# Placing ten small SBUF tensors last in a gated cross-attention and feed-forward kernel

## The chip, the cores and the metric

The kernel runs on one core of a Trainium2 chip. The metric is the device time of one execution in microseconds, as the median of several. All arithmetic is in float32 or in float32r, a form of float32 that TensorE multiplies in one pass at lower precision.

## The reference

There are 32 batches of 128 tokens with 128 features, and a context of the same shape. Cut to what matters:

```python
x = x + tanh(g_xattn) * xattn(layernorm(x), ctx, Wq, Wk, Wv, Wo, bo, mask)
x = x + tanh(g_ffn) * ffn(layernorm(x), W_fc, ..., W_proj, ...)
# xattn: 16 heads of 64; q from x, k and v from ctx
dots = einsum('bhid,bhjd->bhij', q, k) * 64 ** -0.5   # mask, then causal
out = einsum('bhij,bhjd->bhid', softmax(dots), v) @ Wo + bo
# ffn: weights are fake-quantised to 8 bits and get a rank-16 addition
h = gelu(x @ (Wq_fc + 2 * B @ A).T + b_fc)            # 128 -> 512
y = h @ (Wq_proj + 2 * B @ A).T + b_proj              # 512 -> 128
```

## The kernel before, in words

Everything stays in SBUF: X and the context CT are loaded once, X is updated in place and stored in groups of four batches.

**Split projections.** Where precision matters, a float32 operand is split into a high half (rounded to float32r) and a low half (the rest). A product is then three float32r matmuls, high by high, high by low and low by high (`split3`, lines 767 to 770). Query and key projections take columns of `Wq_hi`, `Wq_lo`, `Wk_hi`, `Wk_lo` as the stationary operand and stream 256 columns of `tT_hi`, `tT_lo`, the transposed inputs of a pair of batches (`project_qk`). The value projection has it the other way: `tT_hi`, `tT_lo` are stationary and 512 columns of `Wv_hi`, `Wv_lo` stream (`project_v`). In the feed-forward part the up projection (`ups`) has columns of `W1_hi`, `W1_lo` stationary and streams 512 columns of `tT_hi`, `tT_lo`.

**fp32 matmuls.** Four other kinds run in plain float32 over 128 columns: scores (line 822, both operands in `qk`), attention on values (855, `v` and `probT`), the output projection (867, `headT` stationary, `Wo_sb` streaming) and the down projection (1028, the hidden layer in `v` stationary, `W2T` streaming). Transposes (837, 776, 997) stream `ident`.

**Order.** Each engine's program is written out by hand, batch by batch, in `slot(i, c)`; slots 2 to 13 are a loop of three rounds with a body of four. In a slot TensorE does, in this order: the scores of batch b, transposes of the probabilities of b - 1, the output projection of b - 2, two more groups of transposes, the jobs, and attention on values of b - 1. The jobs of a full slot are a quarter of the projections for a pair ahead: two of query and key (six matmuls each), one of value (three), two of query and key, one of value: 30 split matmuls. VectorE adds the mask and takes the row minima (`rowmin`), ScalarE takes the exponentials (reading `rowmin`, writing `rowsum`), VectorE inverts the sums (`invsum`) and POOL multiplies. Semaphores alone hold the engines together.

**Start.** Six loads on ScalarE's queue (the factors of the rank-16 additions second, then Wq) and the others on SyncE's queue come first; the weights are loaded into `prob` and `probT` as scratch and split from there.

**Placement.** `sb(name, shape)` (line 60) asks for an SBUF tensor in each partition right behind the one before it, starting at a multiple of 32 bytes. So the order of the declarations is the order of the addresses, the same in all partitions. `X` itself starts at 128 modulo 512. The declarations stand at lines 66 to 107.

Of the kernel before, what the change touches and what calls it, by code (L numbers as in the profile page):

```python
# [7 lines left out]
F32R = mybir.dt.float32r  # L8
# [4 lines left out]
P = 128  # L13
BATCHES, HEADS, DH = 32, 16, 64
INNER = HEADS * DH
FF, RANK = 512, 16
CHUNKS = FF // P
FEATS = INNER // P
# [38 lines left out]
def build(nc, x, ctx, mask, g_xattn, g_ffn, Wq, Wk, Wv, Wo, bo, W_fc, b_fc, W_proj, b_proj, lora, out):  # L57
    st = ExitStack()
    with st:
        def sb(name, shape, dt=F32):  # L60
            return st.enter_context(nc.sbuf_tensor(name, shape, dt))
# [15 lines left out]
        prob = sb("prob", [P, 2, HEADS, P])  # L77
        probT = sb("probT", [P, HEADS, P])
        headT = sb("headT", [P, FEATS * P])
        rowmin = sb("rowmin", [P, 2, HEADS])  # L80
        rowsum = sb("rowsum", [P, 2, HEADS])
        invsum = sb("invsum", [P, 2, HEADS])
# [1 line left out]
        meanvar = sb("meanvar", [P, 4, 2])  # L84
        rstd = sb("rstd", [P, 4])
        power = sb("power", [P, 4])
        Wq_hi = sb("Wq_hi", [P, INNER], F32R)
        Wq_lo = sb("Wq_lo", [P, INNER], F32R)
        Wk_hi = sb("Wk_hi", [P, INNER], F32R)
        Wk_lo = sb("Wk_lo", [P, INNER], F32R)  # L90
        Wv_hi = sb("Wv_hi", [P, INNER], F32R)
        Wv_lo = sb("Wv_lo", [P, INNER], F32R)
        Wo_sb = sb("Wo_sb", [P, FEATS, P])
        gates = sb("gates", [P, 2])
        gbias = sb("gbias", [P, 2, P])
        Wf = sb("Wf", [P, 2, FF])
        Wt = sb("Wt", [P, 2, FF])
        W1_hi = sb("W1_hi", [P, FF], F32R)
        W1_lo = sb("W1_lo", [P, FF], F32R)
        W2T = sb("W2T", [P, CHUNKS, P])  # L100
        bfc = sb("bfc", [P, CHUNKS])
        factors = sb("factors", [RANK, 2 * (P + FF)])
        Wl = sb("Wl", [P, 2, FF])
        wabs = sb("wabs", [P, 2])
        wmax = sb("wmax", [2, 1])
        wrow = sb("wrow", [2, P])
        wscale = sb("wscale", [P, 4])

        Afc, BfcT = factors[:, 0:P], factors[:, P:P + FF]
# [99 lines left out]
        def _(pool):  # L209
# [107 lines left out]
            def weight_2():  # L317
                pool.wait_ge(wprep, 14)
                pool.tensor_tensor(W2T[:, :, :].rearrange("p c d -> p (c d)"), Wt[:, 1, :],
                                   gates[:, 1:2].to_broadcast([P, FF]), ALU.mult).then_inc(w12_ready, 1)  # L320
# [445 lines left out]
        def _(pe):  # L766
# [247 lines left out]
            def downs(c):  # L1014
# [5 lines left out]
                for t in range(4):  # L1020
# [6 lines left out]
                    for f in range(CHUNKS):  # L1027
                        m = pe.matmul(dst, hid[:, c % 2, f, t * P:t * P + P], W2T[:, f, :],  # L1028
                                      start=(f == 0), stop=(f == CHUNKS - 1))
# [64 lines left out]
```

## Time and profile before

| | us |
|---|---|
| time, median of 3 runs | 453.17 (452.2 to 453.99) |
| profiled execution, its own time | 453.68 |
| its span, first to last instruction | 451.9 |
| TensorE busy | 442.4 (98%) |
| VectorE busy | 342.3 (76%) |
| ScalarE busy | 330.1 (73%) |
| POOL busy | 198.8 (44%) |

The span is that of one profiled execution, and the 1.8 us between it and that execution's own time lie around the first and last instruction. Busy time of TensorE is time in which at least one matmul is in flight; the duration of a single matmul overlaps those of its neighbours, so a row's mean duration is longer than the distance between two starts. PE is TensorE's matmul, PEld its weight load, DVE VectorE, ACT ScalarE, SP SyncE.

### The profile page before, as it was taken

What the parts mean: (1) busy time and instruction counts of PE and PEld (TensorE: products, weight loads), DVE (VectorE), ACT (ScalarE), POOL (GpSimd) and SP (SyncE); (2) the same over time, 40 slices, a digit from 0 to 9 for tenths busy, and PEclk for the clock granted to TensorE, in tenths of its full rate; (3) what the DMA queues carried; (4) which work ended last, traced back from release to release, by engine and by line L of the source; (5) the groups of instructions that cost most, each with busy time, mean ns of one, the idle gap of its engine ahead of it and who ended that gap; (6) DMA issues with size and microseconds to landing.
All of it is one profiled execution on the core that took longest, in us unless ns stands there. A gap on an engine that the chain in (4) does not pass through costs nothing.

```text
span 451.9 us, 13485 instructions
## 1 busy us (share of the span) xinstructions
PE 442.4 (98%) x4472; PEld 409.1 (91%) x4472; DVE 342.3 (76%) x1681; ACT 330.1 (73%) x1280; POOL 198.8 (44%) x221
## 2 busy tenths in 40 slices
PE   6989999999999999999999999999999999999997
PEld 5879999999999999999999999999999998899897
DVE  3878878878787878788878787878879889745541
ACT  4698777777777778888877777877777778645531
POOL 2465454435453535353544444464545445413420
PEclk9899999999999999999999999999999999999999
DMA  6910000000000000000000000000000000001101
GB/s 212 396 65 2 1 4 1 1 0 0 0 0 0 0 0 1 2 1 2 2 2 1 3 1 2 2 1 2 1 3 2 2 2 2 1 0 48 43 30 71
DMA packets 4548, 10.31 MB, mean 23 GB/s; under 512 B 896, under 2 KB 1920, under 8 KB 4240
## 3 DMA queue, kind: packets, MB, share of 16 engines
q1 hardware_dynamic: 3744, 8.39, 4.9%
q10 hardware_dynamic: 752, 1.26, 0.8%
q8 instruction: 28, 0.46, 0.4%
q14 instruction: 24, 0.20, 0.1%
HBM read 7.56 MB, written 2.10 MB: 21 GB/s over the span
## 4 chain that ended last, share of the span: by engine, by line
PE 93%; DVE 2%; DMA 2%; issue 1%; POOL 1%; ACTq 0%; ACT 0%; POOLq 0%; DVEq 0%
PE A L822 13%; PE O L855 13%; PE T L837 13%; PE O L867 12%; PE A L768 11%; PE A L770 11%; PE A L769 11%; PE T L1028 6%; DMA prob<-in_L_xattn_Wq 2%; DVE prob L517 1%; POOL prob L236 1%; PE A L776 1%; PE O L997 1%; DVE v L492 1%; PE O L918 0%
## 5 line engine op out<-in xcount | busy, mean ns | idle before, releaser
L236 POOL TENSOR_TENSOR prob<-prob,invsum 128x512 f32<-128x512 f32 x128 | 134.7, 1056 | 191.6 <-DVE invsum L525 191.6
L366 ACT ACTIVATE prob<-prob,rowmin 128x128 f32<-128x128 f32 x512 | 198.4, 396 | 0.0
L517 DVE CUSTOM_DVE_ANT_0 prob<-A,bias 128x128 f32<-128x128 f32 x512 | 113.1, 286 | 17.8 <-PE A L822 17.2
L366 ACT ACTIVATION_READ_ACCUMULATOR prob<-prob,rowmin 128x1 f32 x512 | 100.2, 196 | 0.0
L375 ACT ACTIVATE probT<-T 128x512 f32<-128x512 f32 x64 | 37.7, 589 | 78.1 <-PE T L837 78.0
L837 PE MATMUL T<-ident,prob 128*128 128x128 f32 x512 | 68.8, 276 | 1.1 <-POOL prob L236 1.0
L822 PE MATMUL A<-qk 64*128 64x128 f32 x1024 | 66.0, 278 | 1.4 <-ACT qk L360 0.7
L822 PEld LDWEIGHTS A<-qk 64*128 64x128 f32 x1024 | 59.7, 188 | 7.0 <-issue 5.1
L360 ACT ACTIVATE qk<-A 128x512 f32<-128x512 f32 x120 | 64.3, 586 | 1.0 <-PE A L770 0.6
L855 PEld LDWEIGHTS O<-probT,v 128*64 128x64 f32 x1024 | 55.2, 137 | 9.6 <-issue 8.9
L855 PE MATMUL O<-probT,v 128*64 128x128 f32 x1024 | 63.2, 276 | 0.4 <-DVE tT_lo L712 0.4
L867 PE MATMUL O<-Wo_sb,headT 128*128 128x128 f32 x512 | 62.9, 275 | 0.0
L837 PEld LDWEIGHTS T<-ident,prob 128*128 128x128 f32 x512 | 56.4, 141 | 5.7 <-POOL prob L236 1.8
L492 DVE COPY v<-A 128x512 f32<-128x512 f32 x62 | 42.5, 686 | 24.9 <-PE A L770 23.9
L867 PEld LDWEIGHTS O<-Wo_sb,headT 128*128 128x128 f32 x512 | 60.0, 192 | 0.1
L538 DVE COPY headT<-O 128x512 f32<-128x512 f32 x64 | 43.8, 690 | 11.0 <-PE O L855 9.9
L531 DVE COPY probT<-T 128x512 f32<-128x512 f32 x64 | 43.6, 681 | 2.3 <-PE T L837 2.3
L517 DVE DVE_READ_ACCUMULATOR2_ANT rowmin<- 128x1 f32 x512 | 42.6, 83 | 0.0
L443 ACT ACTIVATE v<-A,bfc 128x512 f32<-128x512 f32 x32 | 21.7, 689 | 22.3 <-PE A L770 22.1
L768 PE MATMUL A<-tT_hi,Wq_hi 128*128 128x256 f32 x120 | 35.9, 300 | 0.0
L768 PE MATMUL A<-tT_hi,Wk_hi 128*128 128x256 f32 x120 | 33.4, 279 | 0.0
L769 PE MATMUL A<-tT_lo,Wq_hi 128*128 128x256 f32 x120 | 33.4, 278 | 0.0
(163 smaller groups left out, 735.9 us busy)
## 6 DMA issues: line engine op xcount, KB each, us to landing
CT<-in_ctx SPq DMA_DIRECT2D x1, 1792.0 KB, 11.5
out<-X SPq DMA_DIRECT2D x7, 256.0 KB, 2.0
X<-in_x SPq DMA_DIRECT2D x1, 1664.0 KB, 15.5
prob<-in_L_xattn_Wk SPq DMA_DIRECT2D x2, 256.0 KB, 4.8
prob<-in_L_xattn_Wq ACTq DMA_DIRECT2D x2, 256.0 KB, 7.8
Wo_sb<-in_L_xattn_Wo SPq DMA_DIRECT2D x1, 512.0 KB, 12.1
maskb<-in_mask_BxS_bf SPq DMA_DIRECT2D x1, 448.0 KB, 15.9
CT<-in_ctx SPq DMA_DIRECT2D x2, 128.0 KB, 5.5
```

The lines of the kernel that those rows point to most:

```text
L236: pool.tensor_tensor(pr, pr, invsum[:, c % 2, 4 * g:4 * g + 4].unsqueeze(2) .to_broadcast([P, 4, P]), ALU.mult).then_inc(prob_done, 1)
L360: act.activation(qk[:, c % 2, j], bank[:, :].rearrange("p (a t) -> p a t", a=2), ACT.Copy).then_inc(qk_out, 1)
L366: e = act.activation(prob[:, c % 2, h, :], prob[:, c % 2, h, :], ACT.Exp, bias=rowmin[:, c % 2, h:h + 1], scale=-1.0, accum_out=rowsum[:, ...
L492: dve.tensor_copy(v[:, c % 2, w // 2, 512 * (w % 2):512 * (w % 2) + 512], bank[:, :])\
L517: m = dve.tensor_tensor_reduce(prob[:, c % 2, h, :], A[g][:, n * P:n * P + P], bias[:, c % 2, :], 1.0, FMAX, ALU.add, ALU.min, rowmin[:, c ...
L768: pe.matmul(dst, w_hi, m_hi, start=True, stop=False)
L769: pe.matmul(dst, w_hi, m_lo, start=False, stop=False)
L770: return pe.matmul(dst, w_lo, m_hi, start=False, stop=True)
L822: m = pe.matmul(A[2 * (j // 4) + e][:, j % 4 * P:j % 4 * P + P], qk[rows, par, j, 0, q], qk[rows, par, j, 1, q], start=True, stop=True)
L837: t = pe.transpose(T[g % 2][:, n * P:n * P + P], prob[:, c % 2, 4 * g + n, :], ident[:, :])
L855: m = pe.matmul(O[j // 4][DH * e:DH * e + DH, j % 4 * P:j % 4 * P + P], v[:, par, r, col:col + DH], probT[:, place(j, e), :], start=True, ...
L867: m = pe.matmul(O0[:, 0:P], headT[:, j * P:j * P + P], Wo_sb[:, j, :], start=(j == 0), stop=(j == FEATS - 1))
```

## The change

The seven tensors of row statistics, which stood between `headT` and `Wq_hi`, and `gates`, `bfc`, `wabs`, `wmax`, which stood among the weights, are now declared behind all others, with `wscale` last as before. `wrow`, 512 bytes, stays ahead of them. Shapes, instructions, waits and loads are the same.

```diff
         headT = sb("headT", [P, FEATS * P])
+        Wq_hi = sb("Wq_hi", [P, INNER], F32R)
+        Wq_lo = sb("Wq_lo", [P, INNER], F32R)
+        Wk_hi = sb("Wk_hi", [P, INNER], F32R)
+        Wk_lo = sb("Wk_lo", [P, INNER], F32R)
+        Wv_hi = sb("Wv_hi", [P, INNER], F32R)
+        Wv_lo = sb("Wv_lo", [P, INNER], F32R)
+        Wo_sb = sb("Wo_sb", [P, FEATS, P])
+        gbias = sb("gbias", [P, 2, P])
+        Wf = sb("Wf", [P, 2, FF])
+        Wt = sb("Wt", [P, 2, FF])
+        W1_hi = sb("W1_hi", [P, FF], F32R)
+        W1_lo = sb("W1_lo", [P, FF], F32R)
+        W2T = sb("W2T", [P, CHUNKS, P])
+        factors = sb("factors", [RANK, 2 * (P + FF)])
+        Wl = sb("Wl", [P, 2, FF])
+        wrow = sb("wrow", [2, P])
+
         rowmin = sb("rowmin", [P, 2, HEADS])
         rowsum = sb("rowsum", [P, 2, HEADS])
         invsum = sb("invsum", [P, 2, HEADS])
...
         meanvar = sb("meanvar", [P, 4, 2])
         rstd = sb("rstd", [P, 4])
         power = sb("power", [P, 4])
-        Wq_hi = sb("Wq_hi", [P, INNER], F32R)
...
-        Wo_sb = sb("Wo_sb", [P, FEATS, P])
         gates = sb("gates", [P, 2])
-        gbias = sb("gbias", [P, 2, P])
...
-        W2T = sb("W2T", [P, CHUNKS, P])
         bfc = sb("bfc", [P, CHUNKS])
-        factors = sb("factors", [RANK, 2 * (P + FF)])
-        Wl = sb("Wl", [P, 2, FF])
         wabs = sb("wabs", [P, 2])
         wmax = sb("wmax", [2, 1])
-        wrow = sb("wrow", [2, P])
         wscale = sb("wscale", [P, 4])
```

## Rows read from the trace of the kernel before

**Rows 1.** The page: busy us of each engine, and the chain's shares by line.
```profile
PE 442.4 (98%) x4472; PEld 409.1 (91%) x4472; DVE 342.3 (76%) x1681; ACT 330.1 (73%) x1280; POOL 198.8 (44%) x221
...
PE A L822 13%; PE O L855 13%; PE T L837 13%; PE O L867 12%; PE A L768 11%; PE A L770 11%; PE A L769 11%; PE T L1028 6%; DMA prob<-in_L_xattn_Wq 2%; DVE prob L517 1%; POOL prob L236 1%; PE A L776 1%; PE O L997 1%; DVE v L492 1%; PE O L918 0%
```
**Rows 2.** Stretches: us, busy us of PE, PEld, DVE, ACT, POOL, then clock, DMA.
```profile
200.00:370.00 170.00, 170.00 (x1846) 158.24 (x1844) 140.48 (x709) 132.83 (x550) 82.29 (x90) 1.00 0.01 2
```
**Rows 3.** Waits of ScalarE: line, for what, us in total, times, longest.
```profile
ACT probT L375 <- PE T L837: 78.0, 32, 2.6
```
**Rows 4.** A fast slot's jobs: one group of 210.62 to 211.31 us, then timeline (start, duration us).
```profile
L768 PE MATMUL A<-tT_hi,Wq_hi 128*128 128x256 f32 x1 | 0.3, 276 | 0.0
...
210.63 0.28 PE L768 MATMUL A<-tT_hi,Wq_hi 128*128 128x256 f32 x1
...
211.20 0.28 PE L770 MATMUL A<-tT_hi,Wk_lo 128*128 128x256 f32 x1
211.31 0.39 PE L768 MATMUL A<-Wv_hi,tT_hi 128*128 128x512 f32 x1
211.54 0.39 PE L769 MATMUL A<-Wv_lo,tT_hi 128*128 128x512 f32 x1
```
**Rows 5.** Timeline: one run of scores, cut off at 215.0 and at 215.5 us.
```profile
213.99 1.27 PE L822 MATMUL A<-qk 64*128 64x128 f32 x18
...
213.99 1.72 PE L822 MATMUL A<-qk 64*128 64x128 f32 x26
```
**Rows 6.** Groups of TensorE by line and shape: busy us, mean ns, idle before.
```profile
L768 PE MATMUL A<-tT_hi,Wk_hi 128*128 128x256 f32 x120 | 33.4, 279 | 0.0
L769 PE MATMUL A<-tT_lo,Wq_hi 128*128 128x256 f32 x120 | 33.4, 278 | 0.0
...
L768 PE MATMUL A<-Wv_hi,tT_hi 128*128 128x512 f32 x62 | 24.6, 396 | 0.0
L770 PE MATMUL A<-Wv_hi,tT_lo 128*128 128x512 f32 x62 | 24.5, 396 | 0.0
L769 PE MATMUL A<-Wv_lo,tT_hi 128*128 128x512 f32 x62 | 24.3, 392 | 0.0
...
L769 PE MATMUL A<-tT_lo,W_hi 128*128 128x512 f32 x32 | 12.7, 396 | 0.0
L770 PE MATMUL A<-tT_hi,W_lo 128*128 128x512 f32 x32 | 12.6, 394 | 0.0
```
**Rows 7.** Output and down projection: duration ns min/median/max, first and last start.
```profile
L867 PE MATMUL O<-Wo_sb,headT x512: 272/275/275, 39.4 to 400.9; 128*128 128x128 f32 x171
...
L1028 PE MATMUL T<-W2T,v x256: 271/275/275, 401.4 to 448.9; 128*128 128x128 f32 x128
```
**Rows 8.** Transposes of the probabilities, the same view.
```profile
L837 PE MATMUL T<-ident,prob x512: 272/273/331, 27.0 to 391.9; 128*128 128x128 f32 x171
```
**Rows 9.** A slow slot by line: 255.5 to 256.9 us, then 256.9 to 257.6.
```profile
L770 PE MATMUL A<-tT_hi,Wq_lo 128*128 128x256 f32 x2 | 0.6, 281 | 0.0
...
L768 PE MATMUL A<-Wv_hi,tT_hi 128*128 128x512 f32 x1 | 0.4, 398 | 0.0
L770 PE MATMUL A<-Wv_hi,tT_lo 128*128 128x512 f32 x1 | 0.4, 396 | 0.0
L769 PE MATMUL A<-Wv_lo,tT_hi 128*128 128x512 f32 x1 | 0.4, 393 | 0.0
L770 PE MATMUL A<-tT_hi,Wk_lo 128*128 128x256 f32 x1 | 0.3, 282 | 0.0
```
**Rows 10.** Value and up projection: duration ns min/median/max, first and last start.
```profile
L768 PE MATMUL A<-Wv_hi,tT_hi x62: 390/390/477, 31.4 to 384.1; 128*128 128x512 f32 x62
...
L768 PE MATMUL A<-tT_hi,W_hi x32: 391/399/505, 387.5 to 441.2; 128*128 128x512 f32 x32
...
L769 PE MATMUL A<-tT_lo,W_hi x32: 392/398/400, 387.8 to 441.4; 128*128 128x512 f32 x32
```
**Rows 11.** DMA issues: tile, queue, count, KB, us to landing.
```profile
factors<-in_lora ACTq DMA_DIRECT2D x1, 80.0 KB, 3.3
```

More of the change, by code:

```diff
@@ L86, in build @@
         power = sb("power", [P, 4])
-        Wq_hi = sb("Wq_hi", [P, INNER], F32R)
[L88 to L92, printed above, removed]
-        Wo_sb = sb("Wo_sb", [P, FEATS, P])
-        gates = sb("gates", [P, 2])
-        gbias = sb("gbias", [P, 2, P])
[L96 to L99, printed above, removed]
-        W2T = sb("W2T", [P, CHUNKS, P])
+        gates = sb("gates", [P, 2])
         bfc = sb("bfc", [P, CHUNKS])
-        factors = sb("factors", [RANK, 2 * (P + FF)])
-        Wl = sb("Wl", [P, 2, FF])
         wabs = sb("wabs", [P, 2])
         wmax = sb("wmax", [2, 1])
-        wrow = sb("wrow", [2, P])
         wscale = sb("wscale", [P, 4])
```

## The prediction

> **What bounds the kernel now.** I read the table of busy shares first: TensorE is busy for 442.4 of 451.9 us [rows 1]. The chain of waits, by line, gives TensorE's lines 92% of the span (13 + 13 + 13 + 12 + 11 + 11 + 11 + 6 + 1 + 1), so the time is the sum of what matmuls cost from start to start [rows 1]. The table of stretches shows the same for the loop and what follows it: from 200 to 370 us TensorE is busy for all of the 170 us, at a granted clock of 1.00, the 2.4 GHz level [rows 2]. ScalarE, next in load with VectorE, waits 78.0 us for TensorE's transposes [rows 3]. So only two things can move the time: the spacing of matmuls, and the first 25 us.
>
> The views give a matmul's duration, which overlaps its neighbours. The spacing follows from the timeline: six 256-column matmuls start between 210.63 and 211.31, 0.113 us apart, and each lasts 276 ns [rows 4]. The difference is 163 ns.  A 512-column one of 390 ns has its follower 0.23 us later [rows 4], again 390 - 163 = 227. Hence spacing is duration less 163 ns below.
>
> **What the change does to addresses.** It moves declarations and nothing else; every instruction, wait and DMA stays in its place. Everything declared ahead of the first small tensor has a size that is a multiple of 512 bytes, so X, CT, ident, tT_hi, tT_lo, qk, v, prob, probT and headT share one remainder; call it 0. The row statistics take 3 x 128 + 96 + 3 x 32 = 576 bytes (the two last of 16 bytes round up to 32), so Wq, Wk, Wv in both halves and Wo_sb stand at 64. gates adds 32: gbias, Wf, Wt, W1 and W2T stand at 96. bfc adds 32: factors and Wl stand at 128. Afterwards all these are 0. The distances that go from 64 to 0 are those between the stationary and moving operand of the query, key and value projections (720 matmuls of 256 columns, 186 of 512, in the slots) and of the 512 output matmuls; 96 goes to 0 for the up projection (96) and the down projection (256).
>
> **The fp32 matmuls.** Scores have both operands in qk, distance 0 already. Two rows of one run, 18 in 1.27 us and 26 in 1.72 us, make 8 matmuls or 4 pairs in 0.45 us: 112 ns a pair, two heads side by side [rows 5]. The output projection at distance 64 lasts 275, so 112 apart, and the down projection at 96 the same 275 [rows 6, 7]. Three distances (0, 64, 96), one spacing: cost 0 for 768 matmuls. The transposes are 3 ns quicker, 272 to 273 [rows 8], and so give the other end: if 112 were a price of the distance, 768 x 3 ns = 2.3 us would go. I take 0, since the score pairs, which are at distance 0, lie at 112.
>
> **The split matmuls.** Here there is more to lose or win, because they run at several paces. One slot shows 276 ns; another has them in two jobs running at 281, with the same tensors [rows 4, 9]. By line the means are 279 for one of six groups and 278 for four, where the quickest are 276 [rows 4, 6]. For 512 columns the value projection has 390 at best and means of 396, 392, 396; the up projection has a median of 399 and means of 396 and 394 [rows 6, 10]. Above the settled paces of 276 and 390 stands: for 720 projections, (2 + 2 + 2 + 2 + 3) x 120 for five groups, and 2 x 120 for the first group, counted like the others because its own mean holds the hand-over from the transposes: 1.6 us; for the value projection (6 + 2 + 6) x 62 = 0.9 us; for the up projection (9 + 6 + 4) x 32 = 0.6 us (its first group by the median, as its mean holds waits). Sum 3.1 us, which is all that a quiet stream could give back. The other end, everything at its slow pace: at 281, 3 more for five groups and 2 for one, 17 x 120 = 2.0 us; value projection at 398, 393, 396 as in the slow slot [rows 9], (2 + 1) x 62 = 0.2 us; up projection at its longest, 400 [rows 10], instead of 399, 396, 394, 11 x 32 = 0.4 us. Sum 2.6 us more.
>
> Does distance choose the pace? Two places in every slot have distance 0 already. While the last key matmul streams tT_hi, the weights of the first value matmul are loaded from tT_hi: it starts at 211.20 in the fast slot and its follower at 211.31, 0.11 apart as before it, and in the slow one it lasts 282 beside neighbours of 281 at distance 64 [rows 4, 9]. And the last value matmul streams Wv_hi while Wq_hi is loaded, both at 64: 396 in the slow slot against 398 and 393 of its neighbours at distance 64 [rows 9]. Neither is better than its neighbours; both are single ones, so a stream wholly at distance 0 is not shown. I take the paces as set by how a run of matmuls is entered, and the entry as drawn anew by new addresses: -3.1 to +2.6 us, centre -0.2.
>
> The Trainium skill (TensorE: Matmul & The Clock Gate, "Step-by-step: what each phase is for") says TensorE reads weights and streamed columns through two independent ports, so that loading the next weights takes nothing from the running matmul. By that rule the change is worth exactly 0; rows 4 and 9, with two paces for one instruction, leave more room than the rule does.
>
> **Other engines.** ScalarE reads rowmin, VectorE writes it, POOL reads invsum. Their addresses move, not their shapes. 2% more on ScalarE's 330.1 busy us would be 6.6 us, under the 78 us that it waits for transposes, so TensorE's stream hides it [rows 1, 3]. Cost 0; without that cover the 6.6 us would be the price. DMA: Wo_sb, gbias, gates, Wf, bfc and factors land elsewhere. Only factors (3.3 us) comes near the path, and the start hangs on Wq's load into prob, which doesn't move and holds 2% of the chain [rows 1, 11]. Bounds: a tenth of the 3.3 us either way, 0.3 us, an estimate; I take 0.
>
> **Sum.** 0 + 0 - 0.2 + 0 us. The profiled execution took 453.68 us (span 451.9 and 1.8 around it), the median of the three is 453.17, 0.5 lower. From the median: 453.0 us.
>
> **Rivals.**
> 1. Distance 0 quiets the stream: all split matmuls run at 276 and 390. For it: the paces exist, and fp32 matmuls, some at 0, are steady. Against it: the two places above. 453.2 - 3.1 = 450.1 us.
> 2. Distance 0 takes away the whole excess. Transposes at distance 0 last 272, so 256 columns would come to 272 and 512 columns to twice 109 + 163 = 381. That is 4 x 720 = 2.9 us and 9 x (186 + 96) = 2.5 us beside the 3.1: 8.5 us, 444.7 us (442.4 with the 2.3 of fp32). Against it: 512 columns carry twice the excess of 256 (227 and 113, against 218 and 109), though only one weight load lies beside either; an excess that grows with the columns looks like the stream's own. The same page of the Trainium skill, "Back-to-back issue gap", has columns / 2.4 + 2.5 ns, that is 109 and 216; by it this rival would give 2 ns more on each of 282, an estimate of 0.6 us beyond the 8.5. The rows of this kernel are nowhere that low for split matmuls.
> 3. Slower: load and stream now start at the same place within 512 bytes and meet, at each split matmul, in the query, key, value and up projections. They then stay at 281 and 396 to 400. It decides once it adds 2.3 ns to each of the 1002 (2.3 us, 0.5%). +2.6 us: 455.8 us. For it: the last value matmul, at distance 0, is not at 390 but at 396 [rows 9]. Against: the last key matmul in the fast slot, 0.11 us [rows 4].
> 4. The remainder isn't changed, or the distances within it don't act at all: 453.2 us. This is one result with the forecast.
>
> **Chances.** Forecast with rival 4: 0.42. Rival 1: 0.22, rival 2: 0.16, rival 3: 0.20. A measurement of this kernel tells about 0.5% (2.3 us) from no change; the three runs lie within 0.4%. So faster 0.38, same 0.42, slower 0.20. The range leaves out the better part of rival 2 and the far end of rival 3: 445.0 to 456.0 us. Cases of both signs hold much of it; the forecast alone has 450.1 to 455.8.
>
> **What would show it.** Right: output and down projections still at 275, split ones still in two paces of 276 and 281, means of 278; value matmuls at 390 to 398. Rival 1: maximum and mean of the split groups fall on 276 and 390. Rival 2: groups at 272 and 381 to 385, perhaps 272 for Wo_sb. Rival 3: minima above 276. The forecast is wrong if the group means of lines 768 to 770 move by over 3 ns; if they don't and the time moves, the start up to 25 us or the hand-overs between lines did it.

## The result and the profile after

The changed kernel takes 456.29 us (median of 5, 456.0 to 456.67), the kernel before 453.89 (5 runs beside it). The ratio is 1.0061, with an interval of 1.0043 to 1.0078: slower by 2.0 to 3.5 us. The forecast was 453.0 us and no change; its range ended at 456.0.

The page of the changed kernel, busy us of each engine. Lines are one higher than before.

```profile
span 454.9 us, 13485 instructions
...
PE 447.7 (98%) x4472; PEld 414.2 (91%) x4472; DVE 342.3 (75%) x1681; ACT 330.6 (73%) x1280; POOL 198.8 (44%) x221
```

The number of instructions is the same, VectorE and POOL are busy for exactly as long as before and ScalarE for 0.5 us more; TensorE is busy for 5.3 us more [rows 1]. Of these, 2.9 us lie in the first 25 us (19.73 us busy before, 22.58 after), where the executions below differ by as much (19.88 in e4, 22.30 in e1). Its groups by line and shape, mean ns last but one:

```profile
L868 PE MATMUL O<-Wo_sb,headT 128*128 128x128 f32 x512 | 62.9, 275 | 0.0
L769 PE MATMUL A<-tT_hi,Wq_hi 128*128 128x256 f32 x120 | 36.1, 301 | 0.0
L769 PE MATMUL A<-tT_hi,Wk_hi 128*128 128x256 f32 x120 | 33.9, 283 | 0.0
L771 PE MATMUL A<-tT_hi,Wk_lo 128*128 128x256 f32 x120 | 33.9, 282 | 0.0
L771 PE MATMUL A<-tT_hi,Wq_lo 128*128 128x256 f32 x120 | 33.9, 282 | 0.0
L770 PE MATMUL A<-tT_lo,Wq_hi 128*128 128x256 f32 x120 | 33.8, 282 | 0.0
L770 PE MATMUL A<-tT_lo,Wk_hi 128*128 128x256 f32 x120 | 33.8, 282 | 0.0
L1029 PE MATMUL T<-W2T,v 128*128 128x128 f32 x256 | 29.7, 275 | 0.0
L769 PE MATMUL A<-Wv_hi,tT_hi 128*128 128x512 f32 x62 | 24.8, 400 | 0.0
L770 PE MATMUL A<-Wv_lo,tT_hi 128*128 128x512 f32 x62 | 24.6, 397 | 0.0
L771 PE MATMUL A<-Wv_hi,tT_lo 128*128 128x512 f32 x62 | 24.2, 391 | 0.0
...
L771 PE MATMUL A<-tT_hi,W_lo 128*128 128x512 f32 x32 | 12.6, 393 | 0.0
L770 PE MATMUL A<-tT_lo,W_hi 128*128 128x512 f32 x32 | 12.5, 391 | 0.0
```

Read against [rows 6, 7]: the two fp32 groups have the same 275 ns. The query and key groups went from 278-279 to 282-283. Of the value groups two rose (396 to 400, 392 to 397) and the third fell (396 to 391). The up projection got quicker (396 to 391, 394 to 393). The times of query and key alone add up: 4 ns for five groups of 120, and 1 ns for the first (300 before, 301 here), is 2.5 us; value adds (4 + 5 - 5) x 62 = 0.2 us; the up projection gives back (5 + 1) x 32 = 0.2 us.

The timeline says where in the execution it went. First the start of the scores of batch 2 and of batch 31 in the kernel before:

```profile
36.50 2.06 PE L822 MATMUL A<-qk 64*128 64x128 f32 x32
...
377.13 2.06 PE L822 MATMUL A<-qk 64*128 64x128 f32 x32
```

and in the changed one:

```profile
37.04 2.06 PE L823 MATMUL A<-qk 64*128 64x128 f32 x32
...
380.40 0.83 PE L823 MATMUL A<-qk 64*128 64x128 f32 x10
```

The stretch between them took 340.63 us before and 343.36 after, 2.73 more. Of the span's 3.0 us, 0.54 came before it and -0.3 after it, where the feed-forward part runs. The start is no evidence: over the profiled executions below it ended anywhere from 35.35 to 37.04 us, and these two ends are of layouts whose stretch between is the same. The stretch between is the better gauge: executions with the same distances of the query, key and value weights agree in it within 0.02 us. It is called the middle stretch from here on.

Summed over the middle stretch from each start to the next, its 672 query and key matmuls took 79.84 us before and 82.34 after, its 174 value matmuls 41.76 and 42.02, and all the rest 219.04 and 219.00. So 2.50 of the 2.73 us are query and key, 0.26 are value, and the other matmuls didn't move.

The jobs of one slot of the changed kernel, from the timeline (start, duration us):

```profile
102.39 0.28 PE L771 MATMUL A<-tT_hi,Wq_lo 128*128 128x256 f32 x1
...
103.58 0.40 PE L769 MATMUL A<-Wv_hi,tT_hi 128*128 128x512 f32 x1
...
104.40 0.28 PE L770 MATMUL A<-tT_lo,Wq_hi 128*128 128x256 f32 x1
...
105.71 0.40 PE L769 MATMUL A<-Wv_hi,tT_hi 128*128 128x512 f32 x1
```

The ten steps from 102.39 to 103.58 are 0.119 us each, the eleven from 104.40 to 105.71 too. No full slot has the 0.113 of [rows 4]. The slow pace of [rows 9] was 0.118, and the new pace is one that the kernel before didn't have: of the steps inside full runs of twelve query and key matmuls, 120 ns is the commonest now, and 120 or 121 don't occur before. Their mean went from 115.05 to 119.20 ns.

### The profile page after: what moved, and what is told of

Read it like the earlier page. It is cut to its first block, busy times and chain, and to the rows that moved or that the text cites. A ratio compares the mean times of both kernels' runs of the same rounds, so it can differ in the third digit from the quotient of the medians.

```text
span 454.9 us, 13485 instructions
## 1 busy us (share of the span) xinstructions
PE 447.7 (98%) x4472; PEld 414.2 (91%) x4472; DVE 342.3 (75%) x1681; ACT 330.6 (73%) x1280; POOL 198.8 (44%) x221
## 4 chain that ended last, share of the span: by engine, by line
PE 94%; DVE 2%; issue 1%; POOL 1%; DMA 1%; ACTq 0%; POOLq 0%; DVEq 0%
PE A L823 13%; PE O L856 13%; PE T L838 13%; PE O L868 12%; PE A L769 11%; PE A L770 11%; PE A L771 11%; PE T L1029 6%; DVE prob L518 1%; DMA factors<-in_lora 1%; PE O L919 1%; POOL prob L237 1%; PE A L777 1%; PE O L998 1%; PE T L919 1%
## 5 line engine op out<-in xcount | busy, mean ns | idle before, releaser
L367 ACT ACTIVATION_READ_ACCUMULATOR prob<-prob,rowmin 128x1 f32 x512 | 98.7, 193 | 0.0
L771 PE MATMUL A<-tT_hi,Wk_lo 128*128 128x256 f32 x120 | 33.9, 282 | 0.0
```

What stands on the lines that cost most here:

```text
L367: e = act.activation(prob[:, c % 2, h, :], prob[:, c % 2, h, :], ACT.Exp, bias=rowmin[:, c % 2, h:h + 1], scale=-1.0, accum_out=rowsum[:, ...
L771: return pe.matmul(dst, w_lo, m_hi, start=False, stop=True)
```

## Experiments

Theory A: the distance between the operand that is loaded and the one that streams, modulo 512 bytes, sets the spacing of split matmuls. Theory B: it is the new place of the small tensors. Theory C: the absolute remainder of the weights. Theory D: any new layout draws the pace anew, without regard to distance. Distances are bytes modulo 512, as in the prediction.

### e1: small tensors last, old distances

```diff
+        gap_a = sb("gap_a", [P, 144])    # 576 bytes
         Wq_hi = sb("Wq_hi", [P, INNER], F32R)
...
+        gap_b = sb("gap_b", [P, 8])
         gbias = sb("gbias", [P, 2, P])
...
+        gap_c = sb("gap_c", [P, 8])
         factors = sb("factors", [RANK, 2 * (P + FF)])
```

> The order of the changed kernel, with unused gaps of 576, 32 and 32 bytes ahead of Wq_hi, gbias and factors, so that the large tensors have the addresses of the kernel before (distances 64 and 96) while the small ones stay last. Theory A, the distance between weights and inputs within 512 bytes sets the pace of split matmuls: the time returns to that of the kernel before, 453 to 454.2 us, and the group means of query and key matmuls to 278-279 ns from 282-283. Theory B, it is the small tensors' own place (rowmin, rowsum, invsum read and written by ScalarE, VectorE and POOL): it stays at 456.3 us and 282-283 ns.

453.39 us, ratio to before 0.9994 (0.9985 to 1.0004). One of its groups, and the two starts of its middle stretch:

```profile
L772 PE MATMUL A<-tT_hi,Wk_hi 128*128 128x256 f32 x120 | 33.4, 278 | 0.0
...
36.72 2.06 PE L826 MATMUL A<-qk 64*128 64x128 f32 x32
...
377.36 2.06 PE L826 MATMUL A<-qk 64*128 64x128 f32 x32
```

278 ns and 340.64 us, as before. Theory B falls: the small tensors may lie where they like. What made the kernel slower is the place of the large tensors behind them.

### e2: everything moved by 64 bytes

```diff
+        gap_a = sb("gap_a", [P, 16])
         X = sb("X", [P, BATCHES * P])
```

> The changed kernel with an unused gap of 64 bytes ahead of X: every tensor moves by 64 bytes, all distances stay 0. Theory A (distance alone): nothing changes, 456.3 us and 282-283 ns. Theory C, the absolute remainder of the weights counts (192 before, 128 after): the weights are at 192 again and the time goes back by 1 to 2.5 us. Theory D, any new layout redraws how runs of matmuls are entered: a mean anywhere from 277 to 283 ns.

456.48 us, ratio 1.0062 (1.0042 to 1.0081), with 283 and 282 ns in the key groups. Its middle stretch is 343.36 us, that of the changed kernel:

```profile
36.85 2.06 PE L824 MATMUL A<-qk 64*128 64x128 f32 x32
...
380.21 2.06 PE L824 MATMUL A<-qk 64*128 64x128 f32 x32
```

Theory C falls: the weights stood at 192 modulo 512 again, as before, and it didn't help. Theory D is weakened, since this layout gave back the changed kernel's figures and not others.

### e3: query and key weights alone back to 64

```diff
+        gap_a = sb("gap_a", [P, 16])
         Wq_hi = sb("Wq_hi", [P, INNER], F32R)
...
+        gap_b = sb("gap_b", [P, 112])
         Wv_hi = sb("Wv_hi", [P, INNER], F32R)
```

> The changed kernel with only the query and key weights set back to a distance of 64 (gap of 64 bytes ahead of Wq_hi, of 448 bytes ahead of Wv_hi); Wv, Wo, W1, W2T stay at 0. Theory A: query and key groups return to 278-279 ns or lower, 4 ns x 720 = 2.9 us less than the changed kernel, and the up projection keeps its 391-393 ns of the changed kernel (396-394 before), so about 453.2 us, at or just under the kernel before. If the value projection's distance is what disturbs the runs that follow it, query and key stay at 282-283 and the time at 456 us.

453.25 us, ratio 0.9993 (0.9984 to 1.0003). Groups of e3, then its middle stretch:

```profile
L771 PE MATMUL A<-tT_hi,Wk_hi 128*128 128x256 f32 x120 | 33.3, 278 | 0.0
...
L771 PE MATMUL A<-Wv_hi,tT_hi 128*128 128x512 f32 x62 | 24.7, 399 | 0.0
L772 PE MATMUL A<-Wv_lo,tT_hi 128*128 128x512 f32 x62 | 24.6, 397 | 0.0
L773 PE MATMUL A<-Wv_hi,tT_lo 128*128 128x512 f32 x62 | 24.3, 393 | 0.0
...
36.17 2.06 PE L825 MATMUL A<-qk 64*128 64x128 f32 x32
...
376.67 2.06 PE L825 MATMUL A<-qk 64*128 64x128 f32 x32
```

340.50 us, so moving the query and key weights alone takes back the whole loss in the middle stretch. With value weights at 0 their matmuls stay slow at 399 and 397 and cost 42.05 us of the stretch, 0.29 more than before, yet the stretch is no longer: query and key take 79.44 us, 0.41 less than before. In half of the full slots of the kernel before, the first five steps after a value group were 117, 117, 118, 122 and 118 ns or near that, and only then 113; here they are 113 or 114 at once.

### e4: all weights at 256

A gap of 256 bytes ahead of Wq_hi of the changed kernel, nothing else.

> The changed kernel with a gap of 256 bytes ahead of Wq_hi: all weights at a distance of 256 from the inputs, half of 512. If the remainder by 512 counts, this is the farthest from equality and the time is at or below 453.9 us. If the conflict repeats by 256 bytes or less, as the distances of 0 and 256 in the map with 32-byte steps suggest (120 ns at 256), it is as slow as the changed kernel: 456 to 456.7 us, 282-283 ns.

456.18 us, ratio 1.0056 (1.0039 to 1.0073), query and key at 282-283 ns. Its middle stretch:

```profile
35.35 1.83 PE L824 MATMUL A<-qk 64*128 64x128 f32 x28
...
378.71 2.06 PE L824 MATMUL A<-qk 64*128 64x128 f32 x32
```

343.36 us, to the hundredth the stretch of the changed kernel. Half of 512 bytes apart is as slow as 0. The remainder by 512, as theory A had it, is not what counts for this slow pace; 0 and 256 are alike.

### e5: query and key weights at 96

As e3, with gaps of 96 and 416 bytes.

> The changed kernel with query and key weights alone at a distance of 96 (the quickest stretch of the map, 117.3 ns against 117.8 at 64 and 120.1 at 128). If the map's steady spacings carry over, 0.5 ns x 720 = 0.4 us less than with 64: 452.9 us. If what counts at 64 is the quick pace of 113.3 ns that the map doesn't show, 96 may lose it: 282 ns and 456 us.

455.23 us, ratio 1.0032 (1.0019 to 1.0045), groups of 279 to 281 ns behind the first. Its middle stretch:

```profile
36.46 2.06 PE L825 MATMUL A<-qk 64*128 64x128 f32 x32
...
378.95 2.06 PE L825 MATMUL A<-qk 64*128 64x128 f32 x32
```

342.49 us: slower than at 64 and quicker than at 0. The steady spacings of the first map (below) didn't carry over, and the second half of the expectation was the nearer one, though its 282 ns and 456 us were too much: what counts at 64 is a pace that this map doesn't show.

### e6: the feed-forward part alone at 0

The changed kernel with a gap of 64 bytes ahead of Wq_hi and of 448 ahead of gbias: attention weights at 64 and the feed-forward weights at 0.

> The addresses of the kernel before for the query, key, value and output weights (distance 64), and a distance of 0 for W1, W2T, Wf, Wt and gbias, with the small tensors last. Theory A: the up projection goes from 397 and 394 ns to 391 and 393, (6 + 1) x 32 = 0.2 us under the kernel before, and nothing else moves: 453.4 to 453.7 us beside 453.6 before. If the feed-forward part had its share in the change's loss, it would be slower than before instead.

453.25 us, ratio 0.9994 (0.9985 to 1.0004). From the scores of batch 31 to the last down projection the trace has 71.51 us, as in the changed kernel, against 71.79 in the kernel before and 71.80 in e1: 0.3 us less, for 391 and 393 ns in the up projection. That part of the change was a gain, too small to be told by the times of whole executions. The middle stretch is 340.63 us, as before.

### Maps: TensorE alone

Four further kernels have one working engine besides the loads: ScalarE fills the float32r tensors, and then TensorE alone runs stretches of matmuls (they compute nothing of the reference and store x). The first has stationary tensors at 16 distances, and streams 256 columns of two halves in turn:

```python
for n, w in enumerate(W):                      # W[n] at distance 32 * n
    for k in range(32):
        j = k % 4
        pe.matmul(banks[n % 4][:, 0:256], w[:, j * P:j * P + P], T[:, k % 2, 0:256], start=True, stop=True)
```

> Another kernel: TensorE alone, no other engine at work; 16 stretches of 32 float32r matmuls of 128 stationary and 256 streamed columns, in which the stationary tensor stands at a distance of 0, 32, 64 ... 480 bytes modulo 512 from the streamed one. Theory A: stretches differ, distance 0 at 119 to 120 ns from start to start, some others at 113.3. Theory D: all stretches have the same pace, or each starts at either pace without regard to its distance.

The spacings differ by distance, and each distance from 32 to 224 has the same spacing as the one 256 bytes further on, to 0.1 ns (118.3 at 32 and 288, 117.8 at 64 and 320, 117.2 at 96 and 352). So theory D falls, and the slow paces repeat by 256 bytes. They range from 117.2 ns (96) to 120.0 (128, 160, 256). Distance 0 couldn't be read, since nearly all of the first stretch ran at 213 ns, about half the pace of the rest, at a granted clock that the profile has as 1.00; why isn't shown. None had 113.3, which the expectation named. The second has the kernel's own order of three, behind 80 matmuls of 128 columns:

```python
for w, t in ((0, 0), (0, 1), (1, 0)):          # 0 high, 1 low
    pe.matmul(banks[n % 4][:, 0:256], W[:, w, at:at + P], T[:, t, 0:256], start=(w, t) == (0, 0), stop=w == 1)
```

> TensorE alone, after 80 matmuls that bring its clock up: 16 stretches of 36 split matmuls in the kernel's own order (high by high, high by low, low by high) with 256 streamed columns, weights at 0, 16, 32 ... 240 bytes from the input. Theory A with a smooth conflict of two reading streams: distance 0 and 128 near 120 ns from start to start, 64 and 96 at 117 to 118 or at 113.3, the steps between them in order. If the order of the three matmuls gives the quick pace of 113.3 ns of the kernel before, it shows at 64 and not at 0.

Spacing in ns from start to start, mean of the last 24 steps of each stretch of 36, and beside it the third map, with the inputs stationary and 512 columns of weights streamed. (The first stretch of this map, distance 0, again began at 213 ns and is left out.)

```
distance     0    16    32    48    64    80    96   112   128   144   160   176   192   208   224   240
256 columns  -  118.3 118.3 117.8 113.3 118.8 118.8 120.2 118.6 118.3 120.0 118.1 117.8 116.7 116.7 120.0
512 columns 226.8 231.7 233.3 233.3 228.9 231.1 233.3 231.1 232.1 233.3 234.4 233.3 233.3 234.6 233.3 226.7
```

> The same with the inputs stationary and 512 columns of the weights streamed, as the value projection has it. Theory A: spacings of 227 to 238 ns that depend on the distance; by the changed kernel, whose value projection took 400, 397 and 391 ns (spacings 237, 234, 228), distance 0 has a mean of 233, distance 64 (390 to 398 before) of 228 to 233. If only the weight load is disturbed, 512 columns give it room and all distances lie within 1 ns.

The curve isn't smooth. With 256 columns, 64 stands out alone by 3.4 ns or more. With 512 columns, 0 and 240 do, and the expectation that 0 would be worse than 64 was wrong: a long stream at 0 settles at 226.7 ns. It is the short group of three in the kernel that has 400, 397 and 391, at spacings of about 233, 236 and 229; that three matmuls are over before a pace settles is likely, and not tested. In steps of one float32 (the first stretch, 44, began at 213 ns and is left out):

> TensorE alone, split matmuls with 256 streamed columns as before, stretches of 36 at distances of 44, 48 ... 80 bytes in steps of 4, then 0 twice, 320, 192, 208 and 64. If the conflict is of 16-byte or larger units, 64 to 76 share the pace of 113.3 ns and 60 falls off; if it is of 4-byte words, only some around 64 keep it. Distance 0 after a warm stretch: 118 to 120 ns if it is slow in itself, 113.3 if the slow start of the map's first stretch was a matter of entry. 320 (64 + 256): 113.3 if the pattern repeats by 256 bytes.

```
distance    48    52    56    60    64    68    72    76    80     0   320   192   208    64
spacing   117.8 113.3 117.8 119.7 113.3 118.3 118.3 113.3 118.8 120.0 117.8 117.7 116.7 113.3
```

One group each from the trace of this map: at 60, 64, 68, 76, 80 and 0.

```profile
L57 PE MATMUL A<-T,W 128*128 128x256 f32 x36 | 4.5, 283 | 0.0
...
L57 PE MATMUL A<-T,W 128*128 128x256 f32 x33 | 3.9, 276 | 0.0
...
L57 PE MATMUL A<-T,W 128*128 128x256 f32 x32 | 3.9, 281 | 0.0
...
L57 PE MATMUL A<-T,W 128*128 128x256 f32 x32 | 3.8, 276 | 0.0
...
L57 PE MATMUL A<-T,W 128*128 128x256 f32 x31 | 3.8, 282 | 0.0
...
L57 PE MATMUL A<-T,W 128*128 128x256 f32 x32 | 4.0, 283 | 0.0
```

Behind other stretches, 0 is at 120.0 both times, the pace to which the changed kernel's runs come, and 64 at 113.3 both times, the quick one of [rows 4]. 52, 64 and 76, which are 12 bytes apart, share it and their neighbours by 4 bytes don't. So neither 16 nor 32 bytes is the unit. Each of the distances but 0 and 64 had one stretch, behind its neighbour's; a quick pace that was missed by the way a stretch was entered isn't ruled out for them. 320, which is 64 + 256, had 117.8: the quick pace doesn't repeat by 256 there, or was not entered.

### m5: whole slots on TensorE alone

8 fp32 matmuls (which the trace has as 16) and the jobs of a slot, three times for each pair of distances.

> TensorE alone, in the order of a slot: 8 fp32 matmuls, then jobs of query/key, query/key, value, query/key, query/key, value, three times over, for 16 pairs of distances: 0, 32, 64, 96 for query and key weights with 0, 64, 128, 240 for value weights. Theory A: the slot with (0, 0) is longer than the one with (64, 64) by about (24 x 4 + 6 x 1) = 0.1 us, as in the kernel, with no other engine at work. If it takes the traffic of other engines, the two are equal. By the maps (64, 240) is the quickest: value matmuls at 227 in place of 229.

Starts of slots, first with both distances at 0, then with both at 64:

```profile
33.10 1.95 PE L63 MATMUL A<-ident,raw 128*128 128x128 f32 x16
39.13 1.95 PE L63 MATMUL A<-ident,raw 128*128 128x128 f32 x16
45.16 1.95 PE L63 MATMUL A<-ident,raw 128*128 128x128 f32 x16
...
189.66 1.95 PE L63 MATMUL A<-ident,raw 128*128 128x128 f32 x16
195.58 1.95 PE L63 MATMUL A<-ident,raw 128*128 128x128 f32 x16
201.50 1.95 PE L63 MATMUL A<-ident,raw 128*128 128x128 f32 x16
```

6.03 us against 5.92: 0.11 us a slot with no other engine at work. The kernel's middle stretch holds 28 full slots, and 28 x 0.11 = 3.1 us is about its loss of 2.73. The difference is in the kernel before: here all slots at (64, 64) were entered at the quick pace, there 14 of the 28 had 117 to 119 ns through their first twelve matmuls. The pairs (64, 0) and (96, 0) of this run:

```profile
177.83 1.95 PE L63 MATMUL A<-ident,raw 128*128 128x128 f32 x16
183.74 1.95 PE L63 MATMUL A<-ident,raw 128*128 128x128 f32 x16
...
249.08 1.95 PE L63 MATMUL A<-ident,raw 128*128 128x128 f32 x16
255.08 1.95 PE L63 MATMUL A<-ident,raw 128*128 128x128 f32 x16
```

5.91 and 6.00 us. So the whole slot ranks the kernels as their middle stretches do: 5.91 for e3's 340.50, 5.92 for 340.63 before, 6.00 for e5's 342.49, 6.03 for 343.36 after. Inside a slot at (64, 64) the spacings were 206 116 114 113 113 114 113 113 114 113 113 114, 227 229 231, 118 116 118 122 119 113, those of a fast slot of the kernel before within 1 ns. Of the 16 pairs, (64, 0) was the quickest at 5.91 us; (64, 240), which I had named, took 5.96 to 5.97, since its first job ran at 118.

### e7: query and key weights at 76

```diff
+        gap_a = sb("gap_a", [P, 16])
+        Wqk = sb("Wqk", [P, 4 * INNER + 8], F32R)
+        Wq_hi, Wq_lo, Wk_hi, Wk_lo = (Wqk[:, 3 + INNER * n:3 + INNER * (n + 1)] for n in range(4))
+        gap_b = sb("gap_b", [P, 104])
         Wv_hi = sb("Wv_hi", [P, INNER], F32R)
```

> As the run that set query and key weights alone to 64, but with them at a distance of 76 bytes (a gap of 64 bytes and three float32 columns); everything else at 0. TensorE alone, streams at 52, 64 and 76 ran at 113.3 ns and those at 56, 60, 68, 72 and 80 at 118 to 120. If the kernel follows these streams by the word, 76 is as good as 64: groups at 278 ns or less, 453.3 us, and 451.8 us if at 76 the slow pace of some slots is gone too (1.4 us under). If 64 owes its pace to its 16-byte or 32-byte alignment, 76 gives 281 to 283 ns and 455 to 456.5 us.

453.31 us, ratio 0.9997 (0.9988 to 1.0007). The middle stretch, and two groups:

```profile
36.16 2.06 PE L823 MATMUL A<-qk 64*128 64x128 f32 x32
...
376.64 2.06 PE L823 MATMUL A<-qk 64*128 64x128 f32 x32
...
L771 PE MATMUL A<-tT_hi,Wqk 128*128 128x256 f32 x240 | 66.7, 278 | 0.0
L770 PE MATMUL A<-tT_lo,Wqk 128*128 128x256 f32 x240 | 66.5, 277 | 0.0
```

340.48 us: 76 is as good as 64, in the kernel as on TensorE alone, so the 64 of the kernel before owes its pace to no alignment by 8 bytes or more. The hoped-for 1.4 us didn't come. All but one of the 28 slots reached 113 within their first twelve matmuls, most of them at once or after five slow steps, but the first three steps behind each value group were slow (118, 117, 119 or near that). e1, e3, e6 and e7 all lie 0.1% or less under the kernel before, inside their intervals: no version was shown to beat it.

## Why the prediction was wrong, point by point

- **What bounds the kernel**: held. The loss is TensorE's spacing: in the middle stretch all matmuls but the projections took 219.04 us before and 219.00 after. The rule of duration less 163 ns read the spacings rightly (282 and 119, 276 and 113).
- **The addresses**: held. e1 gives the old distances back and with them the old time.
- **The fp32 matmuls at 0**: held, 275 ns for Wo_sb and W2T before and after, at 64, 96 and 0.
- **Other engines and loads at 0**: held, within e1's interval of 0.9985 to 1.0004. The start differs by 1.7 us between e4 and the changed kernel (35.35 and 37.04), whose middle stretches are the same, so a tenth of a microsecond there can't be told.
- **The split matmuls, "Does distance choose the pace?"**: this is the step that failed: the forecast put the split matmuls at -0.2 us, and the runs showed +2.50 for query and key, +0.26 for value and -0.28 behind batch 31. I took two places with distance 0, each a single matmul amid others, found them no different from their neighbours, and concluded that the entry draws the pace and the distance doesn't. The observation was right, and the inference wrong: a pace is a property of a repeated run. Single matmuls at 0 inside a run at 64 tell nothing of a run at 0, which settles at 120.0 ns against 113.3. I wrote that such a stream was not shown, and should have given that its weight. The bound of "everything at its slow pace", 281 ns, was drawn from the old distances too; the new pace of 283 lies outside it, so the worst case of 2.0 us for query and key came to 2.5.
- **Entry**: half right. At 64 two paces exist, as [rows 4, 9] say. It isn't drawn anew by new addresses, though: in the kernel before, two slots whose first twelve matmuls are slow alternate with two that aren't (once with four), and e1 and e6, which have these query and key distances in another layout, repeat that order slot for slot. At 0 every full slot was slow, at steps of 116 to 125 ns and 119.2 in the mean.
- **Rival 3** named the outcome, its size (+2.6 us forecast, 2.73 in the middle stretch and 2.0 to 3.5 in the time) and its sign: no query or key group has a minimum under 277 ns. The size is in part luck, since two of its four places were off: the up projection got quicker and of the value groups one fell. What it gave as the cause, load and stream starting at the same place and meeting, isn't shown: 256 bytes are as slow as 0 in the kernel, 112, 160 and 240 are on TensorE alone, and 76 is as quick as 64.
- **Rivals 1 and 2** fall: no query or key group came to 276 or 272, and none of 512 columns to 381.
- **The page's rule**: the Trainium skill (TensorE: Matmul & The Clock Gate, "Step-by-step: what each phase is for") says that loading the next weights takes no SBUF read bandwidth from the running matmul. By that rule the change would be worth 0. The traces disagree for float32r: with TensorE alone the same stream of 256 columns is 113.3 or 120.0 ns apart, by the place of the weights. Which of the two reads gives way isn't shown. They agree for fp32, 112 ns at each distance tried.

What stays open is the mechanism below that: why just 52, 64 and 76 are quick, by what step the quick pace repeats, and why half of the slots at 64 enter slowly. That the entry depends on what ran before is shown: in m5 the first twelve matmuls at 64 ran at 113 with value weights at 64 and at 118 with value weights at 240. No run varied the transposes and fp32 matmuls that stand just ahead of a slot's jobs.

## What to carry to other kernels

Where TensorE is the bound and float32r matmuls load new weights each time, the order of SBUF declarations is a parameter, here worth 0.6%. A 32-byte tensor added ahead of the weights can change the time (64 to 96 cost 2 us, e3 and e5), and a comparison of two edits must hold the distances of the large tensors equal. Sharing a remainder isn't the aim; here 0 was the bad choice for 256 streamed columns and a good one for long runs of 512. Measure a repeated run of the very sequence at each distance on TensorE alone: whole slots (m5) ranked four kernels rightly, and the steady pace of another order of matmuls (m1) misled.

## What was not expected of the hardware

Spacing of float32r matmuls depends on the operands' addresses to the float32: 119.7 ns at 60 bytes, 113.3 at 64, 118.3 at 68. And a pace keeps itself up: in the kernel before, with the same order and the same distances, a first run of twelve is at 113 or 114 ns to its end in one slot and at 117 to 119 to its end in another. The order of the operands counts too: on TensorE alone 64 held 113.3 through each stretch in the kernel's order, while with two halves in turn it held 117.8.
